# Reordering GpSimd's work within a period of the token stage

### What does this kernel compute?

```python
h = _L0_tok_ref(x, ...)                                   # patches @ W + b, class token, * pos_embed
h = jnp.concatenate([h, _L0_txt_ref(x_txt, ...)], axis=1) # 64 patches + class token + 128 text tokens
h = h + _L0_attn_ref(_layernorm(h, axis=-1), ...)         # 8 heads, scalar and point distances, softmax
h = h + _L0_ffn_ref(_layernorm(h, axis=-1), ...)          # 64 experts, 2 per token, 256 rows each
...
# in _L0_ffn_ref:
buf = jnp.zeros((E, CAP, d)).at[flat_e, pos].set(x_pairs, mode='drop')   # each row to two experts' slots
...
h = h + _L1_attn_ref(_layernorm(h, axis=-1), ...)         # state-space layer
h = h + _L1_ffn_ref(_layernorm(h, axis=-1), ...)          # 8 experts, 2 per token
```

### Which lines change?

Before, GpSimd issued three scatters, then the copy into hT, then five scatters, then `rstd` and `residual_in`, then `slot_chosen` and `rstd2`. After, the copy comes first, the eight scatters follow in one run, and `residual_in` stands behind `slot_chosen`, ahead of `rstd2`. The waits of each piece and the other engines' programs are the same.

```diff
-            def send_first(x, xf, sli, count):
+            def send_rows(x, xf, sli):
                 pool.wait_ge(slot_ready, done(x))
                 pool.nop(nofuse=True)
-                for n in range(count):
-                    send(x, n, xf, sli)
-
-            def send_rest(x, xf, sli, start):
-                for n in range(start, 2 * TILES):
-                    send(x, n, xf, sli)
+                for n in range(2 * TILES):
+                    G.indirect_dma_start(
...
             def body(r, has, par):
-                if has(5):
-                    send_first(r - 5, xf2[par(5)], sli2[par(5)], 3)
                 if has(0):
                     patches(r)
                 if has(5):
-                    send_rest(r - 5, xf2[par(5)], sli2[par(5)], 3)
+                    send_rows(r - 5, xf2[par(5)], sli2[par(5)])
                 if has(0):
                     rstd(r)
-                    residual_in(r)
                 if has(4):
                     slot_chosen(r - 4, ohk2[par(4)])
+                if has(0):
+                    residual_in(r)
                 if has(3):
                     rstd2(r - 3)
                 if has(5):
```

More of the change, by code:

```diff
@@ L691, in slot_chosen @@
                                 apb[:, None, :, :].broadcast_to([ROWS, 2, TILES, E1]), ALU.mult).then_inc(slot_mm, 1)
[L693 to L697, removed]
-            def send_first(x, xf, sli, count):
+            def send_rows(x, xf, sli):
                 pool.wait_ge(slot_ready, done(x))
                 pool.nop(nofuse=True)
-                for n in range(count):
-                    send(x, n, xf, sli)
-            def send_rest(x, xf, sli, start):
-                for n in range(start, 2 * TILES):
-                    send(x, n, xf, sli)
+                for n in range(2 * TILES):
+                    G.indirect_dma_start(
+                        out=d["buf1"], out_offset=bass.IndirectOffsetOnAxis(ap=sli[:, n:n + 1], axis=0),
+                        in_=xf[:, n % TILES, :], in_offset=None,
+                        bounds_check=SLOTS1 - 1, oob_is_err=False).then_inc(scattered, 16)
             def rows_gone(x):
```

### What does the profiler show before the change?

The page is one execution under the profiler, slowest core; times in us unless marked ns, Lnnn a source line. Parts: engine busy times, 40 slices in busy tenths (PEclk is TensorE's granted clock), DMA queues, the critical chain, the costliest instruction groups (busy, mean ns, idle before and its releaser), DMA issues. The chain is left out here.

```text
span 4300.9 us, 51684 instructions
## 1 busy us (share of the span) xinstructions
PE 2183.4 (51%) x14012; PEld 1350.5 (31%) x14013; DVE 1950.6 (45%) x5846; ACT 1062.7 (25%) x2444; POOL 2506.7 (58%) x1345
## 2 busy tenths in 40 slices
PE   3978777888878755433333333332259996000000
PEld 2845444555545434211121111121125553000000
DVE  3026666666666523555555555555234443111111
ACT  0026455555555323111101010111024443000000
POOL 0002555656666623888888888888410002888887
PEclk9969888988899678555555555555579998555555
DMA  4710000000000044111111111111011111111111
GB/s 167 278 52 9 16 15 14 14 10 11 9 8 6 4 124 120 19 20 21 20 21 20 21 20 21 21 20 20 11 41 59 59 57 45 31 32 31 31 31 30
DMA packets 357484, 167.70 MB, mean 39 GB/s; under 512 B 224567, under 2 KB 342793, under 8 KB 353980
## 3 DMA queue, kind: packets, MB, share of 16 engines
q0 software_dynamic: 229376, 51.48, 8.2%
q1 hardware_dynamic: 111420, 107.23, 7.6%
q10 hardware_dynamic: 16640, 8.39, 0.6%
HBM read 103.83 MB, written 62.62 MB: 39 GB/s over the span
## 5 line engine op out<-in xcount | busy, mean ns | idle before, releaser
L694 POOL DMA_INDIRECT scratch_buf<-xf,slot_i x256 | 559.0, 2184 | 379.8 <-issue 193.5
L1690 POOL DMA_INDIRECT scratch_buf<-s_xg,s_slot_i x256 | 562.8, 2199 | 110.2 <-issue 87.8
L1674 POOL DMA_INDIRECT s_gathered<-scratch_y,s_slots x256 | 555.7, 2171 | 100.0 <-issue 66.6
L2330 POOL DMA_INDIRECT o_gathered<-scratch_y,o_slots x256 | 552.4, 2158 | 97.9 <-issue 69.3
L1273 DVE TENSOR_REDUCE maxima<-scores 97x4 f32<-97x772 f32 x256 | 246.0, 961 | 263.4 <-PE scores L793 263.2
L1760 PE MATMUL s_tr_ps<-cst,s_xg 97*128 97x97 f32 x128 | 29.0, 381 | 554.3 <-DVE s_xg L1945 554.3
L2348 DVE SCALAR_TENSOR_TENSOR o_rows<-o_gathered,o_wts,hres 97x128 f32<-97x128 f32 x128 | 36.5, 347 | 558.7 <-DMA o_gathered<-scratch_y,o_slots 281.2
L2325 POOL COPY o_slots<-slots 97x8 int32 x32 | 6.4, 200 | 463.1 <-PEq L2304 462.9
L798 PE MATMUL turned<-q,k 32*97 32x194 f32 x2048 | 262.3, 379 | 0.9 <-ACT probs L1121 0.9
L793 PE MATMUL scores<-k,q 32*97 32x193 f32 x2048 | 259.5, 376 | 2.8 <-DVE maxima L1273 2.1
L1740 PE MATMUL s_conv_ps<-toep,s_xn 97*128 97x194 f32 x128 | 61.3, 583 | 368.6 <-DVE s_xn L1907 325.7
(11 more groups left out here) (379 smaller groups left out, 5443.2 us busy)
## 6 DMA issues: line engine op xcount, KB each, us to landing
patches<-in_xpat SPq DMA_DIRECT2D x16, 2432.0 KB, 9.0
t_rows<-scratch_buf SPq DMA_DIRECT2D x204, 64.0 KB, 1.8
scratch_y<-t_out SPq DMA_DIRECT2D x51, 256.0 KB, 2.3
scratch_buf<-zrow SPq DMA_DIRECT2D x8, 1024.0 KB, 28.1
x_rows<-scratch_buf SPq DMA_DIRECT2D x16, 512.0 KB, 4.3
scratch_y<-x_out ACTq DMA_DIRECT2D x16, 512.0 KB, 6.3
scratch_buf<-xf,slot_i POOLq DMA_INDIRECT x256, 5.2
x_w<-in_w SPq DMA_DIRECT2D x16, 256.0 KB, 6.2
```

The source lines that it names most:

```text
L694: G.indirect_dma_start(out=d["buf1"], out_offset=bass.IndirectOffsetOnAxis(ap=sli[:, n:n + 1], axis=0), in_=xf[:, n % TILES, :], in_offset ...
L1674: nc.gpsimd.indirect_dma_start(out=ga[:, n, :], out_offset=None, in_=d["y1"], in_offset=bass.IndirectOffsetOnAxis(ap=sl[:, n:n + 1], axis= ...
L1690: nc.gpsimd.indirect_dma_start(out=d["buf2"], out_offset=bass.IndirectOffsetOnAxis(ap=sli[:, n:n + 1], axis=0), in_=xg[:, n % TILES, :], i ...
L2330: nc.gpsimd.indirect_dma_start(out=ga[p][:, n, :], out_offset=None, in_=d["y2"], in_offset=bass.IndirectOffsetOnAxis(ap=sl[p][:, n:n + 1], ...
```

### How fast was the old version?

| what | value |
|---|---|
| profiled execution, span | 4302.76 us, 4300.9 us |
| busy over the span: PE, DVE, ACT, POOL | 2183.4, 1950.6, 1062.7, 2506.7 us |
| 420 to 1380 us: busy PE, DVE, ACT, POOL | 778.27, 640.30, 506.98, 565.55 us of 960 |
| 420 to 1380 us: granted TensorE clock | 0.89 |
| POOL copy into hT (L668), 420 to 1380 us | 25 records, mean 298 ns |
| TensorE's idle time until that copy (L746), 300 to 1800 us | 77.2 us in 27 waits |
| POOL scatters (L694), 420 to 1380 us | 202, mean 2186 ns |
| POOL residual_in (L675), 420 to 1380 us | 25, mean 1251 ns |

### What was predicted before the run?

One loop through GpSimd bounds each period of about 37 us. About 1.6 us gained per period (41 us over 26) less about 1.1 us for TensorE's clock leaves 0.5 us, 13 to 17 us: 4282 us, range 4235 to 4315.

### What happened to the run time?

The edit hardly moved the run time (-0.16%).

The changed kernel takes 4296.02 us (median of 20 executions, 4281.06 to 4304.17) against 4303.06 us before (20 executions, 4294.48 to 4309.23); the ratio is 0.9984, interval 0.9977 to 0.9990. That is 7.0 us, 0.16%: a small gain, within 0.2%. The profiled execution took 4288.51 us, one of the faster ones, so the two profiles lie 14.2 us apart where the medians lie 7.0 us apart.

The account below looks back on a forecast made before the run.

Parts of the forecast that it names:

- the loop through GpSimd sets the period: Mid token stage: scatters and copy hold GpSimd 22.96 us until rstd, then shift, xh, TensorE to next slot_i; period about 37 us.
- shift loses 1.07 us: On VectorE behind rstd: without residual_in beside it, shift falls from 1228 towards 152 ns, some 1.07 us per period off the path.
- the wait moves to xh and costs clock: On TensorE: without the copy's wait, the wait for xh grows and the clock drops throughout, costing about 1.1 us per period.
- the copy's share: On GpSimd: the copy leaving the run of scatters saves 0.30 us and a gap of about 0.2 us per period, on the path.
- with the clock holding: The case in which TensorE's clock does not drop behind the longer wait for xh: about 4245 us.
- The higher chance, 0.62: Whole kernel: chance 0.62 of faster by over 0.2%, against 0.18 within 0.2% and 0.20 slower by over 0.2%.

### Why was the prediction right in its mechanism and wrong in its size?

**The main cause.** The change took about 1.07 us per period off the critical path and gave most of it back through TensorE's clock. Both happen in the stretch that ends every period: from `rstd` on GpSimd through `shift` on VectorE, the normalised rows xh on ScalarE and TensorE's products to the next scatter. The residual addition moved late, alone, made the kernel 0.44% faster (4279.94 us, ratio 0.9956); the copy moved first, alone, made it 0.75% slower (4330.73 us, ratio 1.0075); both together came to 0.16% faster (4296.02 us, ratio 0.9984). With the copy first, TensorE no longer waits for it (77.2 us before, none after), runs ahead beside the scatters (there at a granted clock of 0.86 to 1.00), and stands still at its next wait, for xh (76.7 us before, 142.5 us after). Of 26 such stretches 13 ran at a granted clock of 1.00 before and one after the change; the other 25 ran at 0.69 to 0.89. In the same kernel with the wait filled by seven spare products on TensorE, the eight periods in which these left at most 0.75 us of it and did not delay TensorE ran the stretch at 1.00, in 13.2 to 13.4 us in place of a mean of 15.46 us.

**Right: the loop through GpSimd sets the period.** The prediction read a loop from the eight scatters to rstd, shift, xh, TensorE and back to the slots that the next scatters need. After the change rstd still starts as soon as the last scatter is out, and VectorE waits for it in 27 of 30 periods (22 before).

**Right: shift loses 1.07 us.** The prediction had shift slowed by the residual addition that GpSimd ran beside it. Shift went from 1228 to 162 ns in the median, and to a mean of 162 ns with the residual addition moved alone too. The row of the kernel before shows why:

```profile
1062.18 1.23 DVE L1265 SCALAR_TENSOR_TENSOR shift<-meanvar,rstd 97x4 f32<-97x4 f32 x1 [2.67 <-POOL rstd L681]
```

Shift ended at 1063.41 us, and GpSimd's residual addition, from 1062.13 us for 1.25 us, at 1063.38 us: the small operation ended with the large one. The Trainium skill's page "SBUF — State Buffer", section "SBUF: two separate sides", says that VectorE and GpSimd share a pair of ports under an exclusive lock: where a VectorE instruction with two inputs in SBUF meets a GpSimd instruction that reads SBUF, the one that starts first holds the lock to its end and the other waits. The trace agrees: the addition started first, at 1062.13 us, and shift took 1228 ns beside it and 162 ns without. Not all of the 1.07 us came off the stretch in every kernel: with the residual addition moved alone its mean fell by 0.87 us, and with the copy first already by 1.33 us (16.79 to 15.46 us).

**Right: the wait moves to xh and costs clock.** The prediction said that about half of the periods paid for the lower clock already and put the price of the rest at about 1.1 us per period. With the copy moved first alone the mean stretch grew by 1.18 us, from 15.61 to 16.79 us. Under the full change it fell from 15.61 to 15.46 us; had shift's 1.07 us come off whole it would have been 14.54 us, so by this subtraction the clock took 0.92 us. Before, 13 of 26 periods waited 1.15 us or less for xh and took 14.3 to 14.9 us; the other 13 waited 2.25 us or more and took 15.8 to 17.7 us. After, the wait is 2.5 us or more in 22 of 26. The Trainium skill's page "TensorE: Matmul & The Clock Gate", section "HAM oscillation — how this bites in real kernels", tells of a kernel whose every tile starts at the lower clock behind its wait; the trace agrees, with TensorE's four transposes of xh in 0.83 to 0.88 us behind waits of 4.97 us and longer after the change, and in 0.52 to 0.53 us behind those of 0.79 to 1.15 us before it.

**Wrong: the copy's share.** The step that failed is the gain from taking the copy out of the run of scatters: "0.30 us and a gap of about 0.2 us per period, on the path", 0.5 us in the sum. The run fell from 22.00 to 21.81 us as a mean, 0.19 us, and by 0.13 us with the copy moved alone. Behind the copy the next scatter started after 0.19 us, and back to back the scatters leave 0.30 us between them, so taking the copy and its gap out puts another gap in. With 0.19 us in place of 0.5 us the prediction's own sum, 1.07 + 0.19 - 1.1 us, leaves about 0.2 us per period, some 4 us over 26, where 13 to 17 us were forecast; the medians moved by 7.0 us.

The profiled executions show 0.15 + 0.19 = 0.34 us per period, 8.8 us over 26, and a first rstd behind scatters that came 6.3 us earlier (411.14 against 417.44 us). The one of the changed kernel, at 4288.51 us, was 7.5 us faster than the median, and no run shows which of the two that comes from; so the clock's 0.92 us may be low. Two figures of the prediction don't come out of its sum either: 0.5 us over 26 periods is 13 us, while the forecast of 4282 us takes 16.7 us off the 4298.73 us; and with the clock holding, 41 us less is 4258 us, not 4245 us.

**Not foreseen: the two halves pull against each other.** The prediction named the copy's wait as what lengthens the wait for xh, but priced the change only as a whole and did not ask what either half is worth alone. The price of the clock belongs to the copy: with the residual late, putting the copy first cost 16 us by the medians (4279.94 to 4296.02 us, in two sets of runs; 12 us by the ratios to the kernel before in each set). The range, 4235 to 4315 us, held; it is wide against a change of 7 us. The higher chance, 0.62, went to a gain above 0.2%, which did not come: two large terms nearly cancel, and what is left rested on the small one, the copy's.

### What carries over to other kernels?

Before you remove a wait from an engine that is not the bottleneck, find where it will wait next: here TensorE's wait moved from a place with slack to the head of the critical stretch, and the lower clock behind it cost more than the wait had (31 us with the copy moved first alone). A tiny operation on the path that takes as long as its neighbour on GpSimd may be blocked by it; here moving the neighbour behind the next operation alone was worth 0.44%. When a change has two parts with opposite effects, time each one alone.

### What did the runs show of the hardware that was not expected?

A wait needs not be long to cost clock. In the changed kernel with seven spare products ahead of the transposes of xh, one period still waited 2.52 us for xh: the transposes right behind the wait took 0.55 us, as in the filled period, yet the stretch had a granted clock of 0.89 and took 15.00 us, against 13.21 us at 1.00 where the wait was filled. The wait's length alone does not decide it: behind one of 2.35 us in the same execution the stretch ran at 1.00, in 13.22 us.

Every tenth scatter starts about 3.1 to 4.8 us behind the one before it, where the others start 0.30 us behind, with nothing in the trace that it waits for. (Three in four of these can be seen; the fourth would fall on the first scatter of a run, where GpSimd waits for slot_i anyway.) In the changed kernel it is the fifth scatter of one run and the seventh of the next, ten apart:

```profile
1041.22 2.15 POOL L697 DMA_INDIRECT scratch_buf<-xf,slot_i  x1 [3.62 <-issue]
...
1084.44 2.15 POOL L697 DMA_INDIRECT scratch_buf<-xf,slot_i  x1 [3.49 <-issue]
```

A run that holds such a pause takes 22.2 to 25 us, one without it 19.4 to 20.4 us; in 16 of 26 periods there is one, before and after alike, so the two kernels don't differ in it. What causes it was not tried and stays open.
